# One stage for the model's inputs and its scan

### What is the reference?

```python
h = relu(adj @ x @ gcn_w + gcn_b)
h = (h - mean(h)) * rsqrt(var(h) + EPS) * ln_g + ln_b
xz = h @ w_in
xc, z = xz[:, :256], xz[:, 256:]
xconv = sum(xpad[k:k + L] * conv_w[:, k] for k in range(4)) + conv_b
u = silu(xconv)
dbc = u @ w_xp
dt = softplus(dbc[:, :8] @ w_dt + b_dt)
B, C = dbc[:, 8:24], dbc[:, 24:]
dA = exp(dt[:, :, None] * -exp(A_log)[None])
dBu = dt[:, :, None] * B[:, None, :] * u[:, :, None]
def step(hst, inp):                 # over the 4096 nodes
    dAt, dBut, Ct = inp
    hst = dAt * hst + dBut
    return (hst, hst @ Ct)
_, ys = lax.scan(step, zeros((256, 16)), (dA, dBu, C))
return ((ys + u * D_skip) * silu(z)) @ w_out
```

### Which lines change?

Both stages are replaced by one. It keeps dt, u and silu(z) of a chunk in SBUF; only B and C go through DRAM, to be spread over the partitions. The first chunk's inputs and the second's graph convolution run ahead of the loop of 128 ticks. In the ticks of chunk c each engine's stream has, at fixed ticks, the pieces of chunk c+1's inputs and the graph convolution of chunk c+2; PIECES gives the number of its matmuls in each of the 16 ticks. The convolution reads the adjacency matrix where it lies, without the staging copy. GpSimd now drives the second half in all ticks, B and C come in one row at a time into rings of three, and u*D_skip is added up by TensorE with a scaled identity matrix ahead of a chunk's ticks. In the diff below the lines of the two old stages are left out, and the new ones are cut.

```diff
+def mamba_stage(nc, kept, dram):
...
+    XRING = 4
+    BRING = 3
+    CRING = 3
+    TICKS = STEPS * STATE
+    PIECES = (0, 6, 6, 6, 4, 4, 4, 8, 8, 6, 6, 6, 0, 0, 0, 0)
...
+        row = a.sb("row", [P, CHUNK], F32)
+        h = row[:, :].rearrange("p (b f) -> p b f", b=BLOCKS)
+        dbc = row[0:ROWS + RANK, :]
...
+        dt = [a.sb(f"dt{k}", [P, D, CHUNK], F32) for k in range(2)]
+        du1 = [a.sb(f"du1_{k}", [P, CHUNK], F32) for k in range(2)]
+        B = [a.sb(f"B{k}", [P, CHUNK], F32) for k in range(BRING)]
+        C = [a.sb(f"C{k}", [P, CHUNK], F32) for k in range(CRING)]
+        X = [a.sb(f"X{k}", [P, D, CHUNK], F32) for k in range(XRING)]
...
+        dA = [a.ps(f"dA{d}", [P, CHUNK]) for d in range(D)]
+        du0 = a.ps("du_head", [P, CHUNK])
+        ps_y = a.ps("y", [P, D, CHUNK])
+        ps_ax = a.ps("ax", [P, CHUNK])
+        work = [a.ps(f"work{d}", [P, CHUNK]) for d in range(D)]
...
+            for i in range(TICKS):
+                c, n = split(i)
+                load_C(i)
+                if i + 2 < TICKS:
+                    load_B(i + 2)
...
+                pool.wait_ge(B_loaded[i % BRING], 16 * (i // BRING + 1))
+                pool.tensor_tensor(X[i % XRING][:, 1, :], du1[c % 2][:, :], B[i % BRING][:, :], ALU.mult)\
+                    .then_inc(driven1, 1)
...
+            def weigh(i, d):
+                if d == 0:
+                    pool.wait_ge(C_loaded[i % CRING], 16 * (i // CRING + 1))
+                pool.wait_ge(state_kept, D * i + d + 1)
+                x = X[i % XRING][:, d, :]
+                pool.tensor_tensor(x, x, C[i % CRING][:, :], ALU.mult).then_inc(hC_ready, 1)
...
+            def relu(k):
+                act.wait_ge(h_done, k + 1)
+                act.activation(row[:, :], work[0][:, :], ACT.Relu).then_inc(h_relu, 1)
...
+            def normalize_h(k):
+                act.wait_ge(h_offset, k + 1)
+                for b in range(BLOCKS):
+                    last = act.activation(h[:, b, :], h[:, b, :], ACT.Identity, bias=h_shift[:, b:b + 1],
+                                          scale=h_rstd[:, b, 1:2])
...
+            def magnitudes(k):
+                for d in range(D):
+                    act.wait_ge(steps_done, D * k + d + 1)
+                    act.wait_ge(u_ready, D * k + d + 1)
+                    act.activation(dt[k % 2][:, d, :], work[d][:, :], ACT.Abs, bias=b_dt[:, d, :])
+                    act.activation(work[d][:, :], work[d][:, :], ACT.Relu, bias=b_dt[:, d, :])
+                act.drain()
...
+            def logs(k):
+                for d in range(D):
+                    act.activation(dt[k % 2][:, d, :], dt[k % 2][:, d, :], ACT.Exp, scale=-1.0)
+                act.drain()
+                for d in range(D):
+                    act.activation(dt[k % 2][:, d, :], dt[k % 2][:, d, :], ACT.Ln, bias=1.0).then_inc(log_ready, 1)
...
+            def tanh_z(c):
+                if c > 0:
+                    act.wait_ge(y_ready, c)
+                for d in range(D):
+                    act.wait_ge(z_done, D * c + d + 1)
+                    act.activation(sz[:, d, :], work[d][:, :], ACT.Tanh, scale=0.5).then_inc(tz_ready, 1)
...
+                k = c + 1
+                if n == 2:
+                    tanh_z(c)
+                if n == 9 and c > 0:
                     normalize(c - 1)
+                if n == 10 and c > 0:
+                    store(c - 1)
+                if k < STEPS:
+                    if n == 1:
+                        normalize_h(k)
+                    if n == 4:
+                        keep_hT(k)
+                    if n == 6:
...
+                    if n == 10:
+                        keep_dbc(k)
+                    if n == 11:
+                        magnitudes(k)
+                    if n == 12:
+                        logs(k)
+                if k + 1 < STEPS:
+                    if n == 13:
+                        keep_ax(k + 1)
+                    if n == 14:
+                        relu(k + 1)
...
+            def gcn(k, first, last):
+                for i in range(first, last):
...
+                    mm = pe.matmul(ps_ax[:, :], Gx[:, t, part, :], adj8[:, t, k * CHUNK:(k + 1) * CHUNK],
+                                   start=(i == 0), stop=(i == TILES * 2 - 1))
...
+            def hidden(k):
+                pe.wait_ge(ax_ready, k + 1)
+                if k > 0:
+                    pe.wait_ge(dt_ready, D * (k - 1) + 1)
+                for b in range(BLOCKS):
+                    at = slice(b * P, (b + 1) * P)
+                    pe.matmul(work[0][:, at], row[:, at], gcn_w[:, :], start=True, stop=False)
+                    mm = pe.matmul(work[0][:, at], ones, gcn_b, start=False, stop=True)
...
+            def gate(c):
+                pe.wait_ge(hT_ready, c + 1)
+                if c + 1 < STEPS:
+                    pe.wait_ge(h_relu, c + 2)
+                pe.wait_ge(dt_ready, D * (c + 1))
+                for d in range(D):
+                    pe.matmul(work[d][:, :], w_in[:, (D + d) * P:(D + d + 1) * P], hT[:, :], start=True, stop=True)\
...
+            def low_rank(k):
+                pe.wait_ge(u_ready, D * (k + 1))
+                for d in range(D):
+                    mm = pe.matmul(work[0][0:RANK + ROWS, :], w_xp[:, d, :], u2[:, d, :],
+                                   start=(d == 0), stop=(d == D - 1))
+                mm.then_inc(dbc_done, 1)
...
-                pe.wait_ge(in_loaded[c % 2], loads_of(c))
+                if c > 0:
+                    pe.wait_ge(y_ready, c)
                 for d in range(D):
-                    pe.matmul(ps_y[:, d, :], ident[:, :], ud[c % 2][:, d, :], start=False, stop=False)
+                    mm = pe.matmul(ps_y[:, d, :], skip_w[:, d, :], u2[:, d, :], start=True, stop=False)
+                mm.then_inc(skip_done, 1)
...
+            gcn(0, 0, 64)
...
+            hidden(0)
+            gcn(1, 0, 16)
+            turn(0)
+            gcn(1, 16, 20)
+            project(0, 0)
+            project(0, 1)
+            gcn(1, 20, 40)
+            low_rank(0)
+            gcn(1, 40, 42)
+            steps(0)
+            gcn(1, 42, 64)
+            hidden(1)
             for i in range(TICKS):
                 c, n = split(i)
+                k = c + 1
+                if n == 0:
+                    gate(c)
+                    skip(c)
+                if c + 2 < STEPS:
+                    gcn(c + 2, sum(PIECES[:n]), sum(PIECES[:n + 1]))
...
+                    if n == 6:
+                        project(k, 1)
+                    if n == 9:
+                        low_rank(k)
+                    if n == 10:
+                        steps(k)
+                if n == 4 and c > 0:
+                    output(c - 1)
+                if n == 13 and k + 1 < STEPS:
+                    hidden(k + 1)
                 add(i)
-                if n == 1 and c > 0:
...
+            def conv(k, d):
+                x, out, w = work[d], u2[:, d, :], conv_w[:, d, :]
+                dve.wait_ge(tap_ready, D * k + d + 1)
+                for s in range(1, TAPS):
+                    at = w[:, TAPS - 1 - s:TAPS - s]
+                    dve.scalar_tensor_tensor(out[:, s:], x[:, 0:CHUNK - s], at, out[:, s:], ALU.mult, ALU.add)
+                    dve.drain()
+                    dve.scalar_tensor_tensor(out[:, 0:s], tail[:, d, TAPS - 1 - s:], at, out[:, 0:s],
+                                             ALU.mult, ALU.add)
+                    dve.drain()
+                dve.tensor_copy(tail[:, d, :], x[:, CHUNK - TAPS + 1:]).then_inc(conv_ready, 1)
...
+            def gated(k):
+                for d in range(D):
+                    dve.wait_ge(tanh_ready, D * k + d + 1)
+                    dve.scalar_tensor_tensor(u2[:, d, :], dt[k % 2][:, d, :], 1.0, u2[:, d, :], ALU.add, ALU.mult)\
+                        .then_inc(u_ready, 1)
...
+            def time_steps(k):
+                for d in range(D):
+                    dve.wait_ge(log_ready, D * k + d + 1)
+                    dve.tensor_tensor(dt[k % 2][:, d, :], work[d][:, :], dt[k % 2][:, d, :], ALU.add)\
+                        .then_inc(dt_ready, 1)
+                dve.drain()
+                if k > 1:
+                    dve.wait_ge(driven1, STATE * (k - 1))
+                dve.scalar_tensor_tensor(du1[k % 2][:, :], dt[k % 2][:, 1, :], 0.5, u2[:, 1, :], ALU.mult, ALU.mult)\
+                    .then_inc(du1_ready, 1)
...
+            def head(k):
+                dve.scalar_tensor_tensor(du0[:, :], dt[k % 2][:, 0, :], 0.5, u2[:, 0, :], ALU.mult, ALU.mult)
+                dve.drain().then_inc(du0_ready, 1)
+            def gate(c):
+                for d in range(D):
+                    dve.wait_ge(tz_ready, D * c + d + 1)
+                    dve.scalar_tensor_tensor(sz[:, d, :], sz[:, d, :], 1.0, work[d][:, :], ALU.add, ALU.mult)\
+                        .then_inc(sz_ready, 1)
...
```

(233 more changed lines are left out.)

469 lines of the change are left out of this document (93 added, 376 removed).

### Where does the old version spend its time?

One profiled execution on the slowest core, in us unless ns is written; L12 is line 12 of the kernel. 1 busy time (PEld: TensorE's weight loads), 2 busy tenths in 40 slices (PEclk: granted clock), 3 DMA queues, 4 the chain that ended last, 5 costly groups with the idle time before them and its releaser, 6 DMA issues. The chain is left out here.

```text
span 1762.4 us, 26797 instructions
## 1 busy us (share of the span) xinstructions
PE 1404.5 (80%) x8484; PEld 919.5 (52%) x8484; DVE 1182.6 (67%) x2350; ACT 919.6 (52%) x1763; POOL 549.2 (31%) x485
## 2 busy tenths in 40 slices
PE   5798998599993476767687766996599997699996
PEld 5687787244441121322232223553478886588885
DVE  3864676256564789999999973232767676768786
ACT  1876685134343445445444431000678784688874
POOL 1011000111111799999999970111000000000000
PEclk9899999799996789888988887998799999799998
DMA  8999600544442655655565426553100110221121
GB/s 112 112 115 115 75 28 15 151 156 157 147 144 87 226 186 185 197 189 187 180 203 197 161 90 170 169 157 102 44 30 25 29 30 13 66 54 37 52 54 31
DMA packets 199762, 197.13 MB, mean 112 GB/s; under 512 B 9289, under 2 KB 165906, under 8 KB 199442
## 3 DMA queue, kind: packets, MB, share of 16 engines
q1 hardware_dynamic: 159922, 156.03, 28.8%
q0 software_dynamic: 39728, 40.37, 15.2%
q10 hardware_dynamic: 48, 0.02, 0.0%
HBM read 185.35 MB, written 27.82 MB: 121 GB/s over the span
## 5 line engine op out<-in xcount | busy, mean ns | idle before, releaser
L1509 PE MATMUL scan_y<-scan_X,kept_ident 128*128 128x512 f32 x512 | 303.4, 709 | 163.2 <-POOL scan_X L1445 130.6
L1445 POOL TENSOR_TENSOR scan_X<-scan_X,scan_C 128x512 f32<-128x512 f32 x256 | 318.2, 1271 | 14.8 <-ACT scan_state L1483 14.8
L1557 DVE TENSOR_TENSOR_SCAN scan_X<-scan_dA,scan_state,scan_X 128x512 f32<-128x512 f32 x256 | 315.9, 1266 | 3.8 <-ACT scan_dA L1456 2.9
L1509 PEld LDWEIGHTS scan_y<-scan_X,kept_ident 128*128 128x128 f32 x512 | 96.4, 215 | 359.9 <-POOL scan_X L1445 264.1
L439 PE MATMUL gat_bank<-gat_G,gat_m 128*128 128x259 f16 x2048 | 236.4, 279 | 26.3 <-issue 10.0
L439 PE MATMUL spread_bank<-spread_G,spread_m 128*128 128x260 f16 x2048 | 232.1, 276 | 30.0 <-DVE spread_m L641 26.3
L439 PE MATMUL mix_bank<-mix_G,mix_m 128*128 128x256 f16 x2048 | 228.2, 275 | 29.5 <-DVE mix_m L641 25.7
L439 PEld LDWEIGHTS gat_bank<-gat_G,gat_m 128*128 128x128 fp8e4 x2048 | 202.4, 99 | 60.2 <-issue 28.5
L439 PEld LDWEIGHTS spread_bank<-spread_G,spread_m 128*128 128x128 fp8e4 x2048 | 199.4, 98 | 62.7 <-issue 31.6
L439 PEld LDWEIGHTS mix_bank<-mix_G,mix_m 128*128 128x128 fp8e4 x2048 | 201.7, 99 | 55.9 <-issue 30.7
L1483 ACT ACTIVATE scan_state<-scan_X 128x1 f32<-128x1 f32 x256 | 51.6, 202 | 241.6 <-DVE scan_X L1557 241.6
(11 more groups left out here) (280 smaller groups left out, 1503.0 us busy)
## 6 DMA issues: line engine op xcount, KB each, us to landing
scan_B<-scratch_bc SPq DMA_DIRECT2D x64, 512.0 KB, 4.8
scan_C<-scratch_bc SPq DMA_DIRECT2D x64, 512.0 KB, 3.9
min_stage<-kept_adj SPq DMA_DIRECT2D x64, 256.0 KB, 2.6
gcn_stage<-kept_adj SPq DMA_DIRECT2D x64, 256.0 KB, 2.6
kept_adj<-in_adjT POOLq DMA_DIRECT2D x7, 2048.0 KB, 42.9
scratch_sz<-min_sz POOLq DMA_DIRECT2D x8, 512.0 KB, 3.4
scratch_ud<-min_ud POOLq DMA_DIRECT2D x8, 512.0 KB, 4.0
scratch_dt<-min_dt POOLq DMA_DIRECT2D x8, 512.0 KB, 3.1
```

Of the source, the lines that this page charges most:

```text
L1445: pool.tensor_tensor(x, x, C[slot(i)][:, i % PAIR, :], ALU.mult).then_inc(hC_ready, 1)
L1509: mm = pe.matmul(ps_y[:, d, :], ident[:, :], X[i % XRING][:, d, :], start=(n == 0), stop=(n == STATE - 1))
L1557: dve.tensor_tensor_scan(x, dA[d][:, :], x, state[:, n, d:d + 1], ALU.mult, ALU.add)\
```

### What were the times without the change?

| what | value |
|---|---|
| time, median of 3 (lowest to highest) | 1763.95 us (1761.95 to 1767.37) |
| the profiled execution: time, span | 1763.88 us, 1762.4 us |
| busy share of the span: PE, DVE, ACT, POOL | 80%, 67%, 52%, 31% |
| the inputs stage, by busy time in stretches | from within 300 to 340 us to within 540 to 580 us |
| the scan stage, by busy time in stretches | from within 540 to 580 us to within 1060 to 1080 us |

### Faster or slower?

Change in run time: -4.7%.

The changed kernel takes 1684.16 us (median of 4 runs, 1682.22 to 1686.25) beside 1765.66 us before (4 runs): the ratio is 0.953, with a 95% interval of 0.949 to 0.957. It is faster by 81.5 us.

The account below looks back on a forecast made before the run. TensorE bound the inputs, VectorE and GpSimd the scan; merged, three engines want 63 to 70 us a chunk. About 85 us ahead, seven chunks at 80, one at 65, 15 behind: 725 against 750; forecast 1728 us, 1675 to 1790.

Parts of the forecast that it names:

- the direction: Whole kernel: faster than before, chance 0.76, against 0.06 for no change and 0.18 for slower.
- Both old bounds: Inputs stage: TensorE busy 39.2 of 40 us; scan stage: VectorE and GpSimd 93 of 100 each; together some 750 us.
- hardly any arithmetic saved: Both stages: the change removes a barrier, staging copies and most of the DRAM trip, but hardly any arithmetic.
- a sum by engine: One chunk of the new loop: GpSimd 63 us, VectorE 68 us, TensorE about 70 us.
- The loop: The merged loop of ticks: about 80 us for each of seven chunks, 65 us for the last, without inputs beside it.
- The allowance for uneven ticks and for the ring: Each loop chunk: 10 us added because engines are loaded in different ticks, streams are in order, and the ring has four buffers.
- The 38 us of TensorE's total: TensorE's sums in one loop chunk, put at 303.4/8 = 38 us.
- Ahead of the loop: Before the loop: the load, a whole graph convolution and one chunk's inputs in a chain, about 85 us.
- The sum: Both stages merged: 725 us against 750 us before, so the kernel ends 25 to 40 us sooner.
- The way to the other side: Loop: each tick costs its slowest engine's load, plus cross waits; 90 us a chunk, kernel 1800 us; slower had chance 0.18.
- the cross waits: Loop: TensorE waiting for VectorE's readout and ScalarE for TensorE's projections, on top of tick loads; no separate size given.

### Why was the prediction right and where it missed?

The main cause of the measured outcome is the overlap. The inputs of seven of eight chunks moved out of a stage of 259.9 us (312.78 to 572.68 us), where VectorE was busy half of the time and GpSimd a sixth, into the idle time of the scan. What stands ahead of the first scan fell from 272.6 to 57.0 us; the loop of the scan grew from 462.3 to 597.3 us. The same stage with the same operations, but with each chunk's inputs behind the ticks of the chunk before, took 1813.18 us and not 1684.16 us: without the overlap the change would have cost 48 us instead of bringing 81.5 us. What it dropped besides (the staging copies, most of the trip through DRAM, one barrier) doesn't pay for one merged stage by itself. The prediction had this mechanism and the direction; what failed are the sizes of two terms of its sum, the time ahead of the loop and the loop itself.

Point by point:

- Both old bounds, one behind the other, hardly any arithmetic saved, and so a sum by engine: right, and the sums were close. VectorE was put at 68 us a chunk and was busy 66.5 us; GpSimd at 63 us, 61.9 us measured; TensorE at about 70 us, 63.2 us measured. The 38 us of TensorE's total that were taken from the old scan stage for the sums were 270.9/8 = 33.9 us in the new one.
- The loop: 80 us a chunk and 65 us for the last were forecast, 625 us in all; it took 597.3 us. The allowance for uneven ticks and for the ring, 10 us, was of the right size: VectorE idles (153.4 - 133.0)/2 = 10.2 us a chunk. But it was laid on 70 us, TensorE's total, while the engine that sets the price is VectorE with 66.5 us: 76.7 us a chunk and not 80. That VectorE sets it was shown by taking a little away from each engine: 21.1 us less of VectorE's work made the loop 24.7 us shorter, 22.3 us less of TensorE's 7.7 us, and 33.9 us less of GpSimd's 3.7 us. TensorE's part is the less certain: it goes with a late result for VectorE, and no run took away more.
- Ahead of the loop: 85 us were forecast, as a load, a whole graph convolution and a chain behind one another. It took 57.0 us. The 64 matmuls of the first convolution ran from 316.4 us for 16.7 us, beside the landing and splitting of x, and the chain behind them took 36 us (333.2 to 369.5 us), with the second chunk's convolution in its gaps. This is the largest single miss, 28 us, as large as that of the seven chunks and the last together.
- The sum: 725 us were forecast for 666.7 us, and with some 750 us before (746.9 us measured) a gain of 25 to 40 us, less than half of the 81.5 us. The sum by itself gives 25 us, or about 1739 us; no term stands for the 11 us more in the forecast of 1728 us. The terms that were mis-sized are the time ahead of the loop (85 us, measured 57.0) and the loop (625 us, measured 597.3), most of it seven times 80 us where a chunk took 76.7.
- The way to the other side, each tick at the load of its slowest engine and the cross waits on top, 90 us a chunk: it didn't come. VectorE's stream runs through nearly without waiting for the other engines' share of a tick: in the whole loop it waits 2.2 us for buffers of the ring and 3.7 us for GpSimd's drives. GpSimd, with its shorter total, stands for 93.1 us ahead of its products with C until a scanned state is there, so it keeps up. The cross waits were there, 9.7 us in the whole loop for TensorE at the readouts and 31.8 us for ScalarE at the projections, but all of VectorE's idle time together stayed at 78 us.

### What carries over to other kernels?

Where one stage leaves an engine half idle and the next leaves another one idle, sum each engine's work over both: the fullest engine's total, and here some 15% on top for late results, is the price of the merged loop. A ring of four buffers was enough here to let the others fall back and catch up; no run varied its size. Then price the part that can't be merged, the first chunk, by what really stands in a chain there, and not by adding up loads and matmuls that overlap. Once merged, shorten the fullest engine's work first: here leaving out a few columns on VectorE came back in full, 22.3 us less on TensorE gave 7.7 us, and 7% of GpSimd's work next to nothing.

### What did the runs show of the hardware that was not expected?

A VectorE operation on one column can take as long as one on five hundred, or longer, if it reads two operands from SBUF while GpSimd runs. The carry over the chunk's edge, by operation and shape in the loop of the changed kernel, and the product dt*u of the first half:

```profile
L1392 DVE SCALAR_TENSOR_TENSOR mamba_u<-mamba_tail,mamba_cvec,mamba_u 128x1 f32<-128x1 f32 x14 | 14.4, 1025 | 1.1
...
L1416 DVE SCALAR_TENSOR_TENSOR mamba_du_head<-mamba_dt,mamba_u 128x512 f32<-128x512 f32 x7 | 10.1, 1445 | 0.0
```

The same two operations in the kernel with the inputs behind the ticks, where GpSimd is idle when they start:

```profile
L1413 DVE SCALAR_TENSOR_TENSOR mamba_du_head<-mamba_dt,mamba_u 128x512 f32<-128x512 f32 x6 | 4.2, 694 | 0.0
...
L1389 DVE SCALAR_TENSOR_TENSOR mamba_u<-mamba_tail,mamba_cvec,mamba_u 128x1 f32<-128x1 f32 x12 | 2.6, 220 | 1.0
```

One column takes 220 ns there. In the loop it takes 470 to 880 ns, and once 5304 ns, which lifts the mean to 1025 ns; the product takes 694 ns there and 1445 ns in the loop. The timeline of the changed kernel shows what they wait for; VectorE first:

```profile
565.65 0.88 DVE L1392 SCALAR_TENSOR_TENSOR mamba_u<-mamba_tail,mamba_cvec,mamba_u 128x1 f32<-128x1 f32 x1
```

and GpSimd in the same microseconds:

```profile
565.25 1.27 POOL L1067 TENSOR_TENSOR mamba_X<-mamba_X,mamba_C 128x512 f32<-128x512 f32 x1 [0.45 <-ACT mamba_state L1202]
566.47 1.27 POOL L1058 TENSOR_TENSOR mamba_X<-mamba_du,mamba_B 128x512 f32<-128x512 f32 x1
```

The column's operation starts while GpSimd's product runs (to 566.52 us) and ends with it, at 566.53 us. The one of 5.3 us starts in the second of two products and ends with the fourth instruction behind it, at 407.10 us, when GpSimd pauses:

```profile
401.80 5.30 DVE L1392 SCALAR_TENSOR_TENSOR mamba_u<-mamba_tail,mamba_cvec,mamba_u 128x1 f32<-128x1 f32 x1
```

and GpSimd:

```profile
399.70 2.50 POOL L1067 TENSOR_TENSOR mamba_X<-mamba_X,mamba_C 128x512 f32<-128x512 f32 x2
402.15 1.27 POOL L1058 TENSOR_TENSOR mamba_X<-mamba_du,mamba_B 128x512 f32<-128x512 f32 x1
403.38 2.49 POOL L1067 TENSOR_TENSOR mamba_X<-mamba_X,mamba_C 128x512 f32<-128x512 f32 x2
405.82 1.27 POOL L1058 TENSOR_TENSOR mamba_X<-mamba_du,mamba_B 128x512 f32<-128x512 f32 x1
```

So the wait isn't always over with the one instruction that runs; why VectorE got in between two products at other times, and not here, no run shows. The Trainium skill, "SBUF — State Buffer", section "Who interferes with whom", says that VectorE shares one pair of its SBUF ports with GpSimd, that this pair is an exclusive lock, and that a VectorE instruction with two inputs in SBUF contends with a GpSimd instruction that reads SBUF. The trace agrees, with the numbers above. The same section of the Trainium skill says that a VectorE instruction with at most one input in SBUF, outside the modes that use both port pairs, doesn't contend with GpSimd. The trace agrees here too: the 256 scans, which read the decays from PSUM, take 1248 to 1286 ns each, and the 48 wide operations of the convolution, which read x from PSUM, 724 to 750 ns.
